# A four-stage hybrid transformer block on one core: the first norm's scaling of chunks 1 to 3 moved to ScalarE, GpSimd's clears and weight splits moved to other slots, chunk 1's routing begun at unit 4, function tables touched early

## The edit

- Chunks 1 to 3 of the first norm: VectorE's `first_apply` (subtract the mean, multiply by the reciprocal deviation) is left for chunk 0 alone. For the others GpSimd computes the shift in two more small operations (`first_shift`), and ScalarE does the scaling (`first_scale`) in the same slots, 3, 6 and 10.
- GpSimd's clears: the clear of the second value buffer, one instruction in slot 3, becomes four in slots 3 to 6; its ones go to slot 7, and the clears for maxima and routing go to slot 18.
- The six pieces of expert weights are split two to four slots later (7, 9, 15, 17, 23, 25 instead of 5, 7, 13, 15, 21, 23).
- The statistics of the second norm stand one slot earlier in the first attention (slot 17 of each chunk's cycle instead of 18, and so on every 8 slots).
- The routing of chunk 1 runs in units 4 to 11 of chunk 0 instead of 0 to 9, its weights are turned at unit 14 instead of 13.
- ScalarE runs a one-element Silu in slot 27 of the first attention and a one-element Exp in slot 1 of the second.

```diff
--- before.py
+++ after.py
@@ -193,6 +193,7 @@
         EPS = sb("EPS", [P, CT])
         junk = sb("junk", [P, 1])
         route_junk = sb("route_junk", [P, 1])
+        scratch = sb("scratch", [P, 1])
         DEN = sb("DEN", [P, CT, 4])
         RDEN = sb("RDEN", [P, CT, 4])
 
@@ -262,7 +263,7 @@
         s_qkl = sem("qk_low_done")
         s_out = sem("stored")
 
-        LN = [NormSems(sem, f"ln{k}_", k % 2) for k in range(4)]
+        LN = [NormSems(sem, f"ln{k}_", k != 2) for k in range(4)]
         AT = [AttentionSems(sem, f"at{k}_", k) for k in range(2)]
         FF = [ExpertSems(sem, f"ff{k}_") for k in range(2)]
 
@@ -295,13 +296,13 @@
         ITEMS = SLOTS * CHUNKS
         PAIRS = ITEMS // 2
 
-        PIECE_SLOTS = [5, 7, 13, 15, 21, 23]
+        PIECE_SLOTS = [7, 9, 15, 17, 23, 25]
 
         ROUTE_SLOTS = [{24: (0,), 25: (1,), 26: (2,), 27: (3,), 28: (4,), 29: (5,), 30: (6,), 31: (7,)},
                        {27: (0,), 28: (1,), 29: (2,), 30: (3,), 31: (4,), 32: (5,), 33: (6, 7)}]
         NORM0_STATS = {1: 1, 4: 2, 8: 3}
         NORM0_POWER = {2: 1, 5: 2, 9: 3}
-        NORM0_APPLY = {3: 1, 6: 2, 10: 3}
+        NORM0_SCALE = {3: 1, 6: 2, 10: 3}
         NORM0_TURN = {4: 1, 8: 2, 12: 3}
         NORM0_LOW = {5: 1, 9: 2, 13: 3}
 
@@ -321,9 +322,9 @@
 
         LATE_UNITS = {0: (0, 1), 2: (2,), 3: (3, 4, 5), 4: (6, 7, 8, 9, 10), 5: (11, 12, 13, 14), 6: (15, 16), 7: (17,)}
 
-        ROUTE_AT = {False: {0: (0,), 1: (1,), 2: (2,), 3: (3,), 4: (4,), 6: (5,), 8: (6,), 9: (7,)},
+        ROUTE_AT = {False: {4: (0,), 5: (1,), 6: (2,), 7: (3,), 8: (4,), 9: (5,), 10: (6,), 11: (7,)},
                     True: {0: (0,), 1: (1,), 2: (2,), 4: (3,), 6: (4,), 7: (5,), 8: (6, 7)}}
-        WEIGHTS_UNIT = {False: 13, True: 10}
+        WEIGHTS_UNIT = {False: 14, True: 10}
         STATS_AT = {9: (0, 1), 10: (2, 3)}
         APPLY_AT = {13: (0, 1), 14: (2, 3)}
 
@@ -437,6 +438,14 @@
                 pool.tensor_tensor(RS0[:, c * CT:(c + 1) * CT], VE0[:, c * CT:(c + 1) * CT], NH[:, :], ALU.pow)\
                     .then_inc(LN[0].rs, 1)
 
+            def first_shift(c):
+                pool.wait_ge(LN[0].rs, c + 1)
+                pool.tensor_tensor(RM[:, :], MV0[:, c * CT:(c + 1) * CT, 0], RS0[:, c * CT:(c + 1) * CT],
+                                   ALU.mult).then_inc(LN[0].nb, 1)
+                pool.wait_ge(LN[0].nb, 2 * c - 1)
+                pool.wait_ge(LN[0].xn, c)
+                pool.tensor_tensor(NB[:, :], RM[:, :], NEG[:, :], ALU.mult).then_inc(LN[0].nb, 1)
+
             first_power(0)
             pool.wait_ge(LN[0].xn, 1)
             pool.memset(MASK[:, :, :], 1.0).then_inc(s_pc, 1)
@@ -446,14 +455,20 @@
                                        pattern=[[1, P]], channel_multiplier=-1)
             i.then_inc(s_pc, 1)
 
-            def late_constants():
-
-                pool.memset(V[:, 1, :, :, :], 0.0)
+            def late_zeros(t):
+
+                i = pool.memset(V[:, 1, t, :, :], 0.0)
+                if t == CT - 1:
+                    i.then_inc(s_pc, 1)
+
+            def late_ones():
+                pool.wait_ge(s_pc, 7)
+                pool.memset(V[:, 1, :, :, HD:HD + 1], 1.0).then_inc(s_pc, 1)
+
+            def route_constants():
                 pool.memset(MEXP[:, :, :, :], 0.0)
                 pool.memset(GE[:, :, :], BIG)
                 pool.memset(ME[:, :, :], BIG).then_inc(s_pc, 1)
-                pool.wait_ge(s_pc, 7)
-                pool.memset(V[:, 1, :, :, HD:HD + 1], 1.0).then_inc(s_pc, 1)
 
             def scale_and_shift(L, c):
 
@@ -521,8 +536,13 @@
                         head_keys(g - 2)
                     if n in NORM0_POWER:
                         first_power(NORM0_POWER[n])
-                    if n == 3:
-                        late_constants()
+                        first_shift(NORM0_POWER[n])
+                    if 3 <= n < 3 + CT:
+                        late_zeros(n - 3)
+                    if n == 3 + CT:
+                        late_ones()
+                    if n == 18:
+                        route_constants()
                     if n in PIECE_SLOTS:
                         p = PIECE_SLOTS.index(n)
                         part = slice(UPP * p, UPP * (p + 1))
@@ -596,6 +616,14 @@
 
             first_high_half(0)
 
+            def first_scale(c):
+                act.wait_ge(LN[0].nb, 2 * c)
+                act.wait_ge(LN[0].xt, c)
+                for t in range(CT):
+                    j = c * CT + t
+                    i = act.activation(XN[:, t, :], X[:, j, :], ACT.Identity, bias=NB[:, t:t + 1], scale=RS0[:, j:j + 1])
+                i.then_inc(LN[0].xn, 1)
+
             def unpack():
 
                 act.wait_ge(s_wt, 2)
@@ -685,8 +713,12 @@
                         unpack()
                     if 0 <= n - 3 < ITEMS:
                         last_head(n - 3)
+                    if n in NORM0_SCALE:
+                        first_scale(NORM0_SCALE[n])
                     if n in NORM0_TURN:
                         first_high_half(NORM0_TURN[n])
+                    if n == 27:
+                        act.activation(scratch[:, :], NEG[:, 0:1], ACT.Silu)
                     if n < ITEMS and g == 2:
                         act.wait_ge(A.vm, c + 1)
                         if c >= 2:
@@ -698,6 +730,8 @@
                     if n == 2:
                         qk_high()
                 else:
+                    if n == 1:
+                        act.activation(scratch[:, :], NEG[:, 0:1], ACT.Exp)
                     probabilities(1, n - 4)
                     output()
                     if n + 2 < ITEMS:
@@ -1174,14 +1208,11 @@
                     i = dve.bn_aggr(out=MV0[:, t, :], in_=ST0[:, t, :])
                 i.then_inc(LN[0].mv, 1)
 
-            def first_apply(c):
-                dve.wait_ge(LN[0].mv, c + 1)
-                dve.wait_ge(LN[0].rs, c + 1)
-                if c:
-                    dve.wait_ge(LN[0].xt, c)
+            def first_apply():
+                dve.wait_ge(LN[0].mv, 1)
+                dve.wait_ge(LN[0].rs, 1)
                 for t in range(CT):
-                    j = c * CT + t
-                    i = dve.tensor_scalar(XN[:, t, :], X[:, j, :], MV0[:, j, 0:1], RS0[:, j:j + 1],
+                    i = dve.tensor_scalar(XN[:, t, :], X[:, t, :], MV0[:, t, 0:1], RS0[:, t:t + 1],
                                           ALU.subtract, ALU.mult)
                 i.then_inc(LN[0].xn, 1)
 
@@ -1207,7 +1238,7 @@
             first_stats(0)
             dve.wait_ge(s_pc, 4)
             dve.tensor_reduce(HEADS[:, :], BLOCKS[:, :, :], AX.X, ALU.add).then_inc(s_cd, 1)
-            first_apply(0)
+            first_apply()
             dve.wait_ge(s_wqh, 1)
             dve.tensor_tensor(WQL[:, :, :].rearrange("p a b -> p (a b)"), BANK[0][:, 0:2 * DM],
                               WQH[:, :, :].rearrange("p a b -> p (a b)").bitcast(f32), ALU.subtract).then_inc(s_wql, 1)
@@ -1232,7 +1263,7 @@
 
                 sbi4 = SBI[:, :, :].rearrange("p t (g i j) -> p (t g) i j", i=2, j=2)
                 if part == 0:
-                    dve.wait_ge(s_pc, 8)
+                    dve.wait_ge(s_pc, 9)
                     dve.wait_ge(A.th, c + 1)
 
                     link(1, dve.tensor_scalar(SC[:, :, :], TH64[:, bass.ds(c * CT, CT), :], 0.5, 0.5, ALU.mult, ALU.add))
@@ -1398,7 +1429,7 @@
 
                     if n >= 16 and g == 0 and c - 2 < CHUNKS:
                         residual()
-                    if n >= 18 and g == 2 and c - 2 < CHUNKS:
+                    if n >= 17 and g == (2 if k else 1) and c - 2 < CHUNKS:
                         dve.wait_ge(A.res, c - 1)
                         norm_stats(Lnext, c - 2)
                         norm_aggregate(Lnext, c - 2)
@@ -1419,8 +1450,6 @@
                     side_steps()
                     if n in NORM0_STATS:
                         first_stats(NORM0_STATS[n])
-                    if n in NORM0_APPLY:
-                        first_apply(NORM0_APPLY[n])
                     if n == 2:
                         bias_rows()
                     if n == 5:
```

## The program it belongs to

```python
x = x + linear_attention(layernorm(x))   # causal, 16 heads of 8: phi = elu + 1, num / (den + 1e-5), then Wo and bo
x = x + experts(layernorm(x))
x = x + softmax_attention(layernorm(x))  # 16 heads of 8, bias on q, k, v, then Wo and bo
x = x + experts(layernorm(x))            # the same expert weights again

def layernorm(x):
    return (x - mean(x)) / sqrt(var(x) + 1e-5)

def experts(x):      # 16 experts of 128, 2 shared ones
    s = sigmoid(x @ router_w.T); sb = s + bias
    # of 4 groups of experts the best 2 by the sum of their two highest sb, of those the best 4 experts;
    # their s, divided by their sum and multiplied by 2.5, are the weights `combine`
    y = einsum('etf,efd->etd', silu(x @ gate_w[e]) * (x @ up_w[e]), down_w[e])
    return einsum('etd,te->td', y, combine) + silu(x @ sh_gate_w) * (x @ sh_up_w) @ sh_down_w
```

## Where the time went without the edit

| what | value |
|---|---|
| median of 3 runs | 620.72 us (618.37 to 622.65) |
| the profiled execution: time, span | 619.04 us, 617.3 us |
| its mean granted TensorE clock | 0.971 of full speed |
| TensorE (PE) busy over the span | 547.7 us, 89% |
| VectorE (DVE) | 459.6 us, 74% |
| GpSimd (POOL) | 379.1 us, 61% |
| ScalarE (ACT) | 345.1 us, 56% |
| PE busy from 0 to 120 us, by the table of windows | 91.1 of 120 us |
| PE busy from 120 to 150 us | 23.3 of 30 us |
| PE busy from 165 to 270 us | 105.0 of 105 us |

### Profiler output for the unedited kernel

How to read it: one execution, slowest core, us unless ns; L and a number is a source line. 1 busy time by engine, 2 the same in 40 slices (tenths; PEclk the granted TensorE clock), 3 DMA queues, 4 the chain that set the end, 5 groups by cost and what they waited for, 6 DMA issues and landing times. The chain is left out here.

```text
span 617.3 us, 12093 instructions
## 1 busy us (share of the span) xinstructions
PE 547.7 (89%) x4033; PEld 412.8 (67%) x4033; DVE 459.6 (74%) x1084; ACT 345.1 (56%) x581; POOL 379.1 (61%) x362
## 2 busy tenths in 40 slices
PE   4578988868999999999769998998878999999996
PEld 3456665647888888887435565654557888888884
DVE  4878659867789798568557777788767688796664
ACT  3334464445555555655446777775656555555553
POOL 4676886535666766777837667754136566666664
PEclk9789999999999999999869999998989999999999
DMA  7020200042333424432000000000032344444341
GB/s 185 8 78 2 79 2 2 8 82 82 108 96 126 125 89 122 99 117 52 1 1 2 2 3 2 1 2 1 4 95 89 105 108 139 103 134 127 93 146 31
DMA packets 33864, 40.88 MB, mean 66 GB/s; under 512 B 4994, under 2 KB 17299, under 8 KB 33811
## 3 DMA queue, kind: packets, MB, share of 16 engines
q1 hardware_dynamic: 30704, 39.73, 22.8%
q10 hardware_dynamic: 3106, 0.48, 0.4%
HBM read 38.88 MB, written 1.31 MB: 65 GB/s over the span
## 5 line engine op out<-in xcount | busy, mean ns | idle before, releaser
L559 POOL TENSOR_TENSOR KS<-PT,QS 128x512 fp32r<-128x512 f32 x144 | 185.9, 1292 | 124.3 <-ACT QS L737 115.3
L732 ACT ACTIVATE bank<-bank 128x512 f32<-128x512 f32 x128 | 74.5, 582 | 109.5 <-PE bank L757 109.1
L1454 DVE TENSOR_TENSOR PT<-CS,bank 128x512 f32<-128x512 f32 x128 | 87.5, 683 | 51.1 <-PE bank L757 50.6
L755 PE MATMUL bank<-XH,WH 128*128 128x512 f32 (+1 forms) x288 | 115.4, 401 | 0.8 <-DVE PT L1332 0.8
L757 PE MATMUL bank<-XH,WL 128*128 128x512 f32 (+1 forms) x288 | 113.3, 393 | 0.0
L756 PE MATMUL bank<-XL,WH 128*128 128x512 f32 (+1 forms) x288 | 113.0, 393 | 0.0
L1352 DVE TENSOR_REDUCE MEXP<-bank 128x4 f32<-128x1024 f32 x64 | 78.2, 1222 | 31.9 <-PE bank L864 31.1
L1459 DVE TENSOR_TENSOR PT<-PT,bank 128x512 f32<-128x512 f32 x128 | 88.0, 687 | 10.2 <-ACT bank L732 2.4
L737 ACT ACTIVATE QS<-PT 128x512 fp32r<-128x512 f32 x144 | 90.0, 625 | 5.7 <-DVE PT L1459 5.3
L660 ACT ACTIVATE PT<-bank 128x1024 f32<-128x1024 f32 x64 | 65.4, 1022 | 35.3 <-PE bank L898 35.0
L921 PE MATMUL bank<-PT,V 128*32 128x256 f32 (+1 forms) x1024 | 65.6, 376 | 2.1 <-POOL PT L505 1.3
(11 more groups left out here) (175 smaller groups left out, 937.8 us busy)
## 6 DMA issues: line engine op xcount, KB each, us to landing
CS<-combine_rows SPq DMA_DIRECT2D x128, 256.0 KB, 3.2
out_dram<-X SPq DMA_DIRECT2D x4, 256.0 KB, 3.7
stage<-in_L_ffn_gate_w_dram SPq DMA_DIRECT2D x5, 192.0 KB, 2.6
stage<-in_L_ffn_up_w_dram SPq DMA_DIRECT2D x5, 192.0 KB, 3.0
stage<-in_L_ffn_down_w_dram SPq DMA_DIRECT2D x5, 192.0 KB, 3.8
X<-in_L_attn_a_x_dram SPq DMA_DIRECT2D x1, 768.0 KB, 7.5
X<-in_L_attn_a_x_dram SPq DMA_DIRECT2D x1, 256.0 KB, 3.0
combine_rows<-CB SPq DMA_DIRECT2D x8, 32.0 KB, 2.2
```

The lines of the kernel that those rows point to most:

```text
L559: pool.tensor_tensor(GL[:, (u - 1) % 3, :], GG[:, (u - 1) % 3, :], GH[:, (u - 1) % 3, :].bitcast(f32), ALU.subtract).then_inc(F.gl, 1)
L732: act.activation(TH[:, u, :] if u < SHARED else G[u % 3][:, :], G[u % 3][:, :], ACT.Silu).then_inc(F.th, 1)
L755: pe.matmul(out, wh, vh, start=start, stop=False)
L1454: dve.tensor_tensor(ab, CS[:, e % CBUFS, :], U[u % 3][:, :], ALU.mult).then_inc(F.b, 1)
```

## Measured

Run time went down by 2.8%.

| | kernel before | changed kernel |
|---|---|---|
| median | 620.96 us (618.37 to 622.65, 4 runs) | 602.88 us (601.93 to 605.36, 4 runs) |
| ratio to before | | 0.9719, 95% interval 0.9673 to 0.9764 |
| profiled execution: time, span | 619.04 us, 617.3 us | 603.23 us, 601.5 us |
| PE busy, DVE busy | 547.7 us, 459.6 us | 550.8 us, 441.2 us |

The two profiled executions differ by 15.8 us. TensorE does the same work; what went is the time in which it stood (69.6 us before, 50.7 us after).

A forecast was written before the change was run, and what follows sets the result against it. Expert stages run TensorE without a gap, so time could only come from the two attentions and the joins. Sum: 3 + 3.5 + 0.5 + 0.5 + 2.5 + 1 + 1 - 1.5 = 10.5 us, so 610.2 us, between 604.5 and 616.5.

The forecast's parts named there:

- scaling: First attention, chunks 1 to 3 moved from VectorE to ScalarE: about 3 us back at first stall, 3.5 at second, 0.5 at chunk 3's.
- clock: First attention: about 0.5 us gained from a higher granted TensorE clock.
- crowded slots: Slots 17 and 25 of first attention hold weight splits, norm statistics and, in 25, routing at once: about 1.5 us lost.
- routing: First join to the experts: chunk 1's routing from unit 4 no longer delays the normalised output, giving back about 2.5 us.
- statistics: First join to the experts: the second norm's earlier statistics give another 1 us.
- Exp load: Exp table load of 1.28 us between scores and first probabilities, moved ahead, gives about 1 us.
- Silu load: Silu table load was hidden already, so moving it gives 0.
- The path to the other side: Small routing and statistics operations wait for GpSimd over 1 us each, delayed splits hold first units: all gain lost, 622.7 us.

## Review

### Why the prediction was wrong

The direction was right and the mechanism mostly too, but the size was not: 10.5 us were forecast and 18.1 us came. The main cause of the gain is the routing of chunk 1, which no longer stands on VectorE ahead of the attention's last outputs at either join from an attention to its experts: moved alone, on the kernel before, it took the time from 621.09 to 610.81 us.

The starts of the same instruction in the traces of the two kernels, subtracted, give the lead of the changed one at each place, and so what each stage gave between two profiled executions:

| stage | forecast | lead gained |
|---|---|---|
| first attention (scaling, clock, crowded slots) | 3 + 3.5 + 0.5 + 0.5 - 1.5 = 6 us | 1.3 us |
| first join (routing, statistics) | 2.5 + 1 = 3.5 us | 7.2 us |
| second attention, start (Exp load) | 1 us | 3.7 us |
| second attention, rest | 0 | -1.8 us |
| second join | 0 | 5.4 us |
| sum | 10.5 us | 15.8 us |

No stage gave what was forecast for it, and the misses partly cancel. The rest up to 18.1 us is the spread of executions: the profiled one of the kernel before (619.04 us) is faster than its median (620.96 us).

**The step that failed: routing was counted at one join, and too small there.** The forecast gave 2.5 us for chunk 1's routing at the first join from attention to experts, and 1 us for the earlier statistics. The table of routing units that the change edits is used by both expert layers, so it acts at two joins. The profile of before showed the second one as plainly as the first (timeline, second join):

```profile
452.97 1.29 POOL L559 TENSOR_TENSOR KS<-PT,QS 128x512 fp32r<-128x512 f32 x1 [6.88 <-ACT QS L737]
453.02 1.28 DVE L1245 TENSOR_TENSOR PMX<-SBI 128x32 f32<-128x32 f32 x1
454.22 1.26 POOL L549 TENSOR_TENSOR XL<-XS,XH 128x512 fp32r<-128x512 f32 x1
454.23 1.30 DVE L1246 TENSOR_TENSOR PMN<-SBI 128x32 f32<-128x32 f32 x1
455.44 1.26 POOL L559 TENSOR_TENSOR KS<-PT,QS 128x512 fp32r<-128x512 f32 x1
455.56 1.17 DVE L1248 TENSOR_TENSOR T<-PMX 128x16 f32<-128x16 f32 x1
...
457.45 0.66 PE L973 MATMUL bank<-ident,OTOK 128*128 128x128 f32 x4 [3.39 <-DVE OTOK L1387]
```

The same outputs in the changed kernel, and the first of the three routing operations where they run with GpSimd quiet (first experts, 140.84 us):

```profile
140.84 0.18 DVE L1276 TENSOR_TENSOR PMX<-SBI 128x32 f32<-128x32 f32 x1
...
442.64 0.25 DVE L1410 RECIPROCAL RDEN<-bank 128x16 f32<-128x16 f32 x1
442.93 0.29 DVE L1418 TENSOR_TENSOR OTOK<-bank,RDEN 128x128 f32<-128x128 f32 x1
...
443.52 0.60 PE L1007 MATMUL bank<-ident,OTOK 128*128 128x128 f32 x4
```

Before, three tiny operations of routing that read only SBUF started just behind GpSimd's and ended with them, 1.2 to 1.3 us each where 0.18 us is their length with GpSimd quiet. The normalised output stood behind them and TensorE stood 3.39 us for it. With routing from unit 4 on the output is ready and TensorE does not wait for it. That the second join gained 5.4 us, with nothing else moved there, is the part that the sum left out. The wait alone does not make up the 5.4 us. From the start of the last probabilities to that of expert unit 17 behind them, read from the table of windows:

| | stretch | length | TensorE busy | matmuls | granted clock |
|---|---|---|---|---|---|
| before | 445.97 to 497.35 us | 51.38 us | 45.18 us | 224 | 0.97 |
| changed | 435.60 to 481.57 us | 45.97 us | 43.60 us | 224 | 1.00 |

TensorE stood 3.8 us longer before (6.20 against 2.37 us), and was busy 1.6 us longer with the same 224 matmuls at the lower mean granted clock, 0.97 against 1.00. A stall removed gave back more than its own length.

**The main cause, as measured.** The kernel before with nothing but the routing moved took 610.81 us instead of 621.09: 10.3 of the 18.1 us (8.0 us between the two profiled executions). The changed kernel with only the routing put back took 617.86 us instead of 602.88: 15.0 us (10.0 between the profiled ones). The traces place it: 3.5 and 5.6 us at the two joins when added alone, 4.7 and 5.3 us when taken away. More than half of the gain is therefore routing that no longer stands ahead of the attention's last outputs. It needs the rest to pay fully: all of the change but the routing is worth 3.2 us, the routing alone 10.3, both 18.1. The traces tell part of why: at the first join the attention's outputs and the second norm's rows are two inputs that come late together, and with the routing alone moved TensorE stood 4.4 us for the rows, where it had stood 2.0 us for them before and 0.6 us with the whole change. The kernel with all but the routing move also ran in a wide band, 613.2 to 622.0 us, at mean granted clocks from 0.971 down to 0.952, and why it did is left open.

**The earlier statistics: right cause, term too small.** Forecast 1 us. With them put back one slot the changed kernel took 606.62 us, 3.7 us more by the medians (the intervals overlap at their edge) and 3.6 us between the profiled executions. At the first join TensorE then stood 4.4 us for the normalised rows that ScalarE makes, instead of 0.6 us for them and 1.7 us for the attention's output, and its granted clock fell to 0.67 and 0.61 in two windows of 4 us there that had 1.00 with the whole change.

**The stalls of the first norm's scaling: right, and then lost.** Forecast 3 + 3.5 + 0.5 us and 0.5 us of clock, less 1.5 us for crowded slots. The lead over the kernel before reached 8.3 us at item 7 of 32, a little more than that, but fell to 1.3 us at the last item of the first attention; the loss was 7 us, not 1.5. With only the scaling put back on VectorE the last item came 3.1 us later than in the changed kernel and 1.8 us later than in the kernel before. So in these traces the scaling's new place keeps 3.1 us and the other moves in that attention cost 1.8 (the earlier statistics 0.5, the splits none; the clears were not tried apart). By the medians (605.80 against 602.88 us, intervals that overlap) even the 3 us are not certain. Two places hold most of the loss in the changed kernel. Behind the weight split in slot 9 TensorE stood 2.61 us for head keys, and behind slot 25, which now holds a split, statistics and routing at once, it stood 2.98 us for VectorE:

```profile
45.66 1.26 PE L879 MATMUL bank<-PQ,CS 32*128 32x256 f32 x8 [2.61 <-POOL CS L529]
...
90.94 2.64 POOL L550 TENSOR_TENSOR WL<-stage,WH 128x1152 fp32r<-128x1152 f32 x1
...
93.55 0.76 DVE L1277 TENSOR_TENSOR PMN<-SBI 128x32 f32<-128x32 f32 x1
...
94.35 0.94 DVE L1279 TENSOR_TENSOR T<-PMX 128x16 f32<-128x16 f32 x1
...
96.94 1.26 PE L879 MATMUL bank<-PQ,CS 32*128 32x256 f32 x8 [2.98 <-DVE PT L1363]
```

The windows behind it show what that idle time did to the clock:

```profile
90.00:94.00 4.00, 3.71 (x57) 2.60 (x56) 3.89 (x17) 1.85 (x4) 3.76 (x3) 1.00 0.00 0
94.00:98.00 4.00, 1.06 (x11) 1.04 (x15) 3.40 (x12) 0.00 (x0) 2.84 (x6) 0.83 0.00 0
98.00:102.00 4.00, 4.00 (x40) 2.55 (x36) 2.95 (x15) 3.20 (x7) 1.72 (x2) 0.50 0.03 6
```

After a stretch in which TensorE worked 1.06 of 4 us the granted clock is 0.50, the level of 1.2 GHz, and TensorE is busy throughout while it catches up. With the weight splits put back in their old slots (each two slots earlier) the kernel took 603.69 us, no gain: the stall of 2.7 us a split came at earlier items instead and the attention ended within 0.3 us of the same time. So a split of 2.6 us on GpSimd costs about the same in either slot; the expected relief or penalty from moving it is none.

**The second attention's start: one part right, one not seen.** Forecast 1 us for the Exp table load; the lead grew by 3.7 us. The load itself gave 1.2 us of it at the first probabilities, and without the one-element Exp that start is 1.5 us longer in the trace. The other part stood in the kernel before:

```profile
313.32 2.92 DVE L1158 TENSOR_SCALAR XN<-X,MV,RS 128x128 f32<-128x128 f32 x4 [2.23 <-POOL RS L470]
313.78 1.04 POOL L483 TENSOR_TENSOR HP<-PHI,HEADS 128x512 fp32r<-128x512 f32 x1 [0.57 <-ACT PHI L628]
314.90 1.26 POOL L493 TENSOR_TENSOR KS<-PHI,HP 128x512 fp32r<-128x512 f32 x1
...
317.76 0.80 PE L898 MATMUL bank<-Q,KS 25*128 25x256 f32 x4 [4.12 <-DVE Q L1363]
```

It scaled the last chunk's rows on VectorE for 2.92 us with GpSimd beside it, and TensorE then stood 4.12 us. In the trace of the changed kernel and in those of all six experiments, with the routing moved or put back, with or without the one-element Exp, the same scaling took 1.11 to 1.12 us; in the changed kernel GpSimd's next operation began at 304.51 us, after the scaling's end at 303.76. With only the routing moved, the lead grew by 1.5 us over the same start. So it depends on the moment at which the two engines meet and was not to be read from one trace. The forecast of 0 for the Silu load was not tried apart; from the last item of the first attention to the first expert unit the lead grew by 0.4 us, so it can be worth little.

**Not in the sum: the second attention's end, 1.8 us lost.** From 408 to 431.6 us the changed kernel's granted clock was 0.75 and 0.81; from 420 to 442 us the kernel before had 0.88 and 0.96. TensorE's waits add up to 4.1 us in either kernel (405 to 432 us in the changed one, 415 to 442 us before) and the order of work is the same, so this is clock, not waiting. Why the clock was lower in this execution stays open.

**The path to the other side** (small operations in slots 17 and 25 and units 4 to 11 take everything back) was half real: slots 9 and 25 took back most of the scaling's gain, the units next to nothing: from 136 to 156 us, where chunk 1's routing now runs, TensorE was busy 19.38 of 20.00 us, and the one wait, 0.62 us, was for ScalarE's normalised rows.

The contention rule of the Trainium skill, page "SBUF — State Buffer", section "Who interferes with whom", says that VectorE and GpSimd share one pair of SBUF ports as an exclusive lock: a VectorE operation with two SBUF inputs meets a GpSimd one that reads SBUF, one in a two-port mode, which `tensor_scalar` can enter, meets any, and one with a single SBUF input outside those modes meets none. The traces agree: the routing's operations on two SBUF inputs ended with GpSimd's operation (1.28 us instead of 0.18), the scaling stretched beside clears too (before, the first of its four blocks took 3.53 us, from 19.51 to 23.04 us, and GpSimd ran nothing but clears from 20.59 us to the block's end), and the masking, which has one input in PSUM, took 1.32 to 1.36 us in every trace, with a weight split beside it or not.

### What to carry to other kernels

When a table or helper is shared by two layers, look up every place that it acts on before summing, and read the wait there in the trace of before: here the second one was worth 5.4 us. Short side work of VectorE that reads only SBUF belongs where TensorE has queued work to cover it, not ahead of the operation that the last outputs wait for; its own length (0.18 us) says nothing of its price (1.3 us and all that stands behind it). A gain early in a long chain of engines is only worth what is left of it at the next stage bound by one engine (here 8.3 us became 1.3), so follow the lead at a marker instruction through the whole stage before counting it.

### What was not expected of the hardware

- An Exp table load took 1.28 us and the first probabilities started 0.01 us behind it (with the one-element Exp left out: load at 295.68, next instruction at 296.97). The Trainium skill, page "ScalarE: Activation LUTs", section "What ACT_TABLE_LOAD costs", gives 1283 ns for the load, as the trace has it, and a further 1380 ns of drain; that drain is not to be seen in these rows, and the measurement decides. Nor is it where ScalarE was busy ahead of the load: in the changed kernel an activation of 0.69 us began at 286.81 us, the load at 287.51 and the next activation at 288.81.
- Kernels of nearly the same code spread differently: the one with only the routing moved lay within 1.1 us over four runs, the one with the splits put back within 7.2 us over four, the one with all but the routing within 8.8 us over ten, its slowest at the lowest mean clock (0.952). Differences of 3 us between two such kernels need more than medians of four runs.
